# Three chunks of fc2 moved between the ninth and tenth block of fc1, in a transformer layer with routed experts

**Trace summary.** The page is one execution under the profiler, slowest core; times in us unless marked ns, Lnnn a source line. Parts: engine busy times, 40 slices in busy tenths (PEclk is TensorE's granted clock), DMA queues, the critical chain, the costliest instruction groups (busy, mean ns, idle before and its releaser), DMA issues. The chain is left out here.

```text
span 1638.1 us, 47699 instructions
## 1 busy us (share of the span) xinstructions
PE 1540.3 (94%) x16247; PEld 1311.3 (80%) x16247; DVE 1268.1 (77%) x2920; ACT 1086.1 (66%) x2284; POOL 945.6 (58%) x1585
## 2 busy tenths in 40 slices
PE   4999999999999999999999999998556999999997
PEld 3788888888888888888888888887445888888876
DVE  7988898888888888888888988887684555655543
ACT  3777777776777777777777767767105556767553
POOL 5856556556556566565565565564205677766763
PEclk9999999999999999999999999999657999999999
DMA  4001001001001001010010010011302344334422
GB/s 166 21 12 41 28 28 41 28 28 41 28 28 40 28 32 37 28 40 28 27 41 28 28 41 28 25 31 32 122 4 75 69 91 98 95 79 92 103 27 27
DMA packets 56726, 77.35 MB, mean 47 GB/s; under 512 B 8160, under 2 KB 50272, under 8 KB 54496
## 3 DMA queue, kind: packets, MB, share of 16 engines
q1 hardware_dynamic: 44256, 57.58, 10.9%
q0 software_dynamic: 12288, 17.05, 6.1%
HBM read 49.17 MB, written 25.43 MB: 46 GB/s over the span
## 5 line engine op out<-in xcount | busy, mean ns | idle before, releaser
L348 POOL TENSOR_TENSOR prob<-prob,p_inv 128x512 f32<-128x512 f32 x128 | 135.4, 1059 | 386.9 <-DVE p_inv L506 386.9
L787 PE MATMUL bank<-w_hi,h_hi 128*128 128x512 f32 x768 | 329.8, 429 | 6.4 <-POOL w_lo L308 2.9
L787 PE MATMUL bank<-w_lo,h_hi 128*128 128x512 f32 x768 | 305.3, 398 | 0.0
L787 PE MATMUL bank<-w_hi,h_lo 128*128 128x512 f32 x768 | 305.0, 397 | 0.0
L360 POOL TENSOR_TENSOR raw<-raw,rstd 128x512 f32<-128x512 f32 x256 | 263.7, 1062 | 5.0
L677 ACT COPY pT<-bank 64x256 f32<-64x256 f32 x512 | 188.0, 367 | 48.2 <-PE bank L843 42.1
L658 ACT ACTIVATE sq<-raw 128x512 f32<-128x512 f32 x256 | 160.9, 628 | 41.7 <-DVE ss L477 25.3
L469 DVE COPY raw<-bank 128x512 f32<-128x512 f32 x256 | 175.3, 686 | 13.2 <-PE bank L787 10.9
L787 PEld LDWEIGHTS bank<-w_hi,h_hi 128*128 128x128 f32 x768 | 145.6, 190 | 38.3 <-POOL w_lo L308 3.3
L787 PEld LDWEIGHTS bank<-w_hi,h_lo 128*128 128x128 f32 x768 | 145.3, 189 | 34.8
L477 DVE TENSOR_REDUCE ss<-sq 128x8 f32<-128x512 f32 x256 | 166.5, 671 | 0.3 <-ACT sq L658 0.3
(11 more groups left out here) (167 smaller groups left out, 3962.1 us busy)
## 6 DMA issues: line engine op xcount, KB each, us to landing
tokx<-row SPq DMA_DIRECT2D x64, 132.0 KB, 1.8
xs<-in_x SPq DMA_DIRECT2D x64, 128.0 KB, 2.1
xr<-in_x SPq DMA_DIRECT2D x64, 128.0 KB, 2.2
out_x<-tok SPq DMA_DIRECT2D x64, 128.0 KB, 2.1
f_raw<-in_fc1T SPq DMA_DIRECT2D x8, 1024.0 KB, 5.1
f_raw<-in_fc2T SPq DMA_DIRECT2D x8, 1024.0 KB, 4.8
raw<-in_wqkvT SPq DMA_DIRECT2D x4, 512.0 KB, 5.8
v_sb<-in_wqkvT SPq DMA_DIRECT2D x2, 512.0 KB, 7.7
```

What stands on the lines that cost most here:

```text
L348: nc.gpsimd.tensor_tensor(part, part, p_inv[:, half, :].unsqueeze(2).broadcast_to((P, HB, SEQ)), ALU.mult).then_inc(prob_done, 1)
L787: last = nc.tensor.matmul(qkv_bank[b % 3][:], hh[:, r, k, :], ww[:, k, cut], start=n == 0, stop=n == 3 * KD - 1)
```

**Timings so far.**

| | before |
|---|---|
| time, median of 3 runs | 1640.01 us (1639.19 to 1642.21) |
| the profiled execution's own time | 1639.94 us |
| its span in the trace | 1638.1 us |
| PE busy | 1540.3 us (94%) |
| DVE busy | 1268.1 us (77%) |
| ACT busy | 1086.1 us (66%) |
| POOL busy | 945.6 us (58%) |

**Computes.**

```python
vals, idx = jax.lax.top_k(gate.T, k_cap)          # E = 8 experts, k_cap = 1024 tokens each
idx_flat = idx.T.reshape(-1)
w = vals.T
g = _ln(tok[idx_flat], mlp_g, mlp_b).reshape(k_cap, E, d)   # d = 256
y = jnp.einsum('ked,ehd->keh', g, fc1s) + b1s               # h = 1024
y = jax.nn.gelu(y, approximate=True)
y = jnp.einsum('keh,edh->ked', y, fc2s) + b2s
y = y * w[..., None]
tok = tok.at[idx_flat].add(y.reshape(-1, d))
```

**Change tried.** Every engine's instruction order in stage C is changed in the same way. Chunks 0 to 2 of fc2, with their biases and results, stand behind fc1's ninth block (`n == MB`); chunks 3 to 7 stay behind the sixteenth. The transposes for the next expert come after chunks 4 and 5 and no longer after 2 and 3. On GpSimd the first three scatters come ahead of the low half of f1's split; on the scalar engine the high half comes after bias 3, as before, of which the first three are now issued earlier.

```diff
-    TR_AFTER = 2
+    TR_AFTER = 4
+    EARLY = 3
...
# GpSimd, step
                 if more:
                     gather(e + 1, 1 - r)
-                    split_f1(e + 1)
                 all_added(pool, e)
                 for c in range(CH):
+                    if more and c == EARLY:
+                        split_f1(e + 1)
                     pool.wait_ge(res_done, CH * e + c + 1)
...
# vector engine, step, inside the loop over the 16 blocks
-                for c in range(TR_AFTER + 1):
+                    if n == MB:
+                        for c in range(EARLY):
+                            result(e, r, c)
+                for c in range(EARLY, TR_AFTER + 1):
                     result(e, r, c)
...
# scalar engine, step, inside the loop over the 16 blocks
-                for c in range(CH // 2):
+                    if n == MB:
+                        for c in range(EARLY):
+                            bias(e, r, c)
+                for c in range(EARLY, TR_AFTER):
                     bias(e, r, c)
                 if more:
                     for p in range(PIECES):
                         split_f1(e + 1, p)
+                bias(e, r, TR_AFTER)
+                if more:
                     gain(e + 1, 0)
                     gain(e + 1, 1)
-                bias(e, r, CH // 2)
+                bias(e, r, TR_AFTER + 1)
                 if more:
                     gain(e + 1, 2)
                     gain(e + 1, 3)
-                for c in range(CH // 2 + 1, CH):
+                for c in range(TR_AFTER + 2, CH):
                     bias(e, r, c)
...
# matrix engine, step, inside the loop over the 16 blocks
                     fc1(e, n)
...
-                for c in range(CH):
+                    if n == MB:
+                        for c in range(EARLY):
+                            fc2(e, c, more)
+                for c in range(EARLY, CH):
                     fc2(e, c, more)
                     if more and c in (TR_AFTER, TR_AFTER + 1):
                         transposes(e + 1, 1 - r, c - TR_AFTER)
```

**After the run.** Slower: a run takes 0.63% more time than it did.

The changed kernel is slower: the ratio of its time to that of the kernel before is 1.0063, with a 95% interval of 1.0048 to 1.0078 (the two medians below, taken alone, give 1.0067).

What follows compares the result with a forecast made beforehand. The matrix engine was taken to set stage C's pace; an added wait of about 1.0 us in each of eight experts, about 8 us, gave 1640.0 + 8.2 = 1648.2 us, range 1645.0 to 1651.5 us.

Steps and rivals of the forecast that it cites:

- the matrix engine bounds stage C: In stage C from 1430 to 1480 us: matrix engine busy 49.90 of 50.00 us, other engines at most 36.46.
- the wait would be 0.91 us: Behind fc1's ninth block: matrix engine stands still from 1453.12 to 1454.03 us for y_lo of block eight, 0.91 us.
- the restart: Behind fc1's ninth block: starting again after the 0.91 us stop, included in an estimated 1.0 us per expert.
- The sum: Whole kernel: 1640.0 + 8.2 = 1648.2 us, with about 8 us told for eight experts.
- the fifth chunk: After fc1's sixteenth block: one 2.81 us chunk precedes it; the last y_lo ends 0.54 us before it needs it.
- the new order of f1's split, transposes and scatters: Inside the five chunks left behind fc1, 5 x 2.81 = 14.1 us: expected off the path.
- the tail: After the last expert: it still ends with the same chunk, result and scatter, so its length stays.
- the break might repay its cost: fc1's later blocks, other experts: scalar engine catches up, repaying 1 us each, for 1640 us; chance within 0.2% 0.08, faster 0.04.

**Why the prediction was right in direction and a little short in size.**

The main cause of the slower time is one wait for each expert. The first moved chunk of fc2 waits at its head for y_lo of fc1's eighth block, the low half of gelu's result and the last thing computed from that block, and this is finished only about 1 us after the ninth block's matmuls have been issued. The matrix engine, which paces this stage, stands still behind the ninth block for that long, and stage C, the part of the kernel with the experts, grew from 382.86 to 391.64 us, by 8.78 us. With the same three chunks one block later, behind the tenth block, the kernel took 1641.66 us against 1641.49 us before, a ratio of 1.000 (0.9991 to 1.001), and the wait was gone. What the chunk's data alone would have cost is open: it reads that y_lo only in its fifteenth matmul, 2.54 us after its first, and no run put the wait there.

- That the matrix engine bounds stage C and that the change can gain only where it waits: shown. From 1430 to 1480 us it was busy for 49.90 of 50 us before and for 49.04 after, while its busy time in the whole execution stayed at 1541 us.
- That the wait would be 0.91 us, estimated as 1.0 us with the restart, and about 8 us for eight experts: the mechanism and the 0.91 us are right, and the allowance for the restart, about 0.1 us, is low. In one expert y_lo ended 0.90 us after the chunk's first possible start (1457.19 - 1456.29); the chunk started 0.13 us after that, and its second matmul came another 0.10 us later than usual. Stage C's 8.78 us are 1.10 us for each expert. The sum had 8.2 us, where eight times 1.0 us are 8.0; no source was given for the difference.
- That the fifth chunk, the second one behind fc1, would not wait for y_lo of the sixteenth block, with 0.54 us of room: shown. It started at 1478.16 us, and that y_lo had ended at 1477.61, 0.55 us earlier.
- That the new order of f1's split, transposes and scatters is off the path: shown. With the whole new order and the chunks one block later the kernel took 1641.66 us, as said above. With no chunk moved, the split ahead of all scatters and the rest of the new order it took 1642.2 us, a ratio of 1.0003 (0.9992 to 1.0014).
- That the tail keeps its length: shown. From the last matmul to the end of the span it was 1638.1 - 1628.96 = 9.1 us before and 1645.4 - 1636.50 = 8.9 us after.
- That the break might repay its cost, because fc1's later blocks wait for the scalar engine in other experts: it does not. The trace before has no such wait over 0.1 us behind the start of the ninth block to repay: the two that it lists, 2.8 us together, are in the first and the last expert, ahead of that block, and they were still there after the change (3.1 us). The kernel with the break behind the tenth block, which has the break without the new wait, is no faster than the one before.
- The predicted 1648.2 us were 3.1 us under the median of 1651.3 us, which lies inside the range by only 0.2 us; that it does is partly luck. About 0.6 us is the size of the wait. The difference of the medians, 11.0 us, is 2.2 us larger than the growth of stage C, and the interval of the ratio, 7.9 to 12.8 us on 1640.26 us, covers both. With 19 runs of the kernel before (median 1641.49 us) and four more of the changed one (1651.23 us) the difference is 9.7 us, 1 us above the growth of stage C; by these runs the time that the sum started from, 1640.0 us, was 1.5 us low. Where stage C begins varies as well: two traces of the changed kernel agree on its length within 0.1 us and start it 2.9 us apart. Most of these 2.9 us arise where attention ends and the granted clock falls, 0.67 in one trace and 0.83 in the other from 1140 to 1160 us; why it fell at different times is open. A range of 3 us on either side left little room for it.

**What to carry to other kernels.**

Work moved into the pacing engine's stream is free only if what it waits for is finished when its turn comes: count from the last producer in the chain, here matmul, gelu, copy and subtraction, and not from the matmul that feeds it. One more block of cover (1.36 us against a lag of about 1 us) made the difference between 0.6% slower and no change. Look, too, at where the wait stands: here it stood at the head of sixteen matmuls for a tile that only the fifteenth reads. And where the pacing engine is idle for only 0.10 of 50 us, a new order of its work has next to nothing to win.

**What the runs showed of the hardware.**

A short stop of the matrix engine cost little more than its own length, and a longer one far more. In the changed kernel 7.0 us of listed waits (8.3 us from start to start, less the usual distance) made stage C 8.8 us longer, and the granted clock from 1262 to 1640 us was 1.00. With the chunks moved behind the eighth block 18.0 us of listed waits, 2.2 to 2.5 us each, made it 31.0 us longer than in the kernel before: behind seven of the eight stops the matmuls went at the pace of the 1.2 GHz level for some microseconds. In the first expert they did so at once, in the other six 0.5 to 1.1 us after the restart. From 1262 to 1640 us the granted clock of that kernel averaged 0.96.

There a pair of matmuls of 512 and 256 columns took 0.64 us at the lower clock and 0.35 us at the higher one. The Trainium skill, page "TensorE: Matmul & The Clock Gate", section "Wait — 56ns, not 53.3ns?", gives start to start 426.7 ns at the lower clock and 215.7 ns at the higher for 512 columns. The lower clock agrees (0.43 us in the trace with the chunks behind the eighth block); at the higher clock fc1's matmuls start every 0.227 us here (42 of them in 9.52 us of the kernel before), 5% slower than that page of the Trainium skill says, and it is the measured number, rounded to 0.23 us, that is used above.

In the kernel before (1448.90 and 1449.24 us) as in the changed one (1457.32 and 1457.65 us) the first matmul after a wait is followed by the next after 0.33 to 0.34 us and not 0.23 us. Behind the changed kernel's other stops it was 0.30 to 0.33 us, so that a stop costs about 0.1 us more than the late start itself.
